# A scoring kernel with its buffers shared out anew: four staging slots and sixteen table pieces

## The edit

The two buffers have the same size, 1024 float32 per partition, and their sum stays 20. A load is issued sixteen pieces ahead in place of twelve, and ScalarE waits for the store four back in place of eight. Nothing else differs.

```diff
 PIECE, COLS = 1024, 512
 SPLITS = PIECE // COLS
 NPIECE = -(-ITEMS // PIECE)
-RING, STAGES = 12, 8
+RING, STAGES = 16, 4
```

## What the kernel has to compute

```python
item_emb = emb_table[seq]                            # 1024 x 200 x 128
u = (item_emb @ s_w + s_b).reshape(b, s, 4, 128).transpose(0, 2, 1, 3)
capsule_b = zeros(b, 4, s)
for _ in range(3):
    capsule_b = where(m == 0, -10000.0, capsule_b)
    c = softmax(capsule_b, axis=1)
    v = squash(einsum('bks,bksd->bkd', c, u))
    capsule_b = capsule_b + einsum('bksd,bkd->bks', u, v)
w = softmax(einsum('bd,bkd->bk', emb_table[seq[:, -1]], v), axis=-1)
score = einsum('bk,bkd->bd', w, v) @ emb_table.T     # 1024 x 100000
```

## Where the time went without the edit

| | |
|---|---|
| median of three runs | 2466.36 us (2465.69 to 2466.54) |
| the profiled execution | 2466.01 us, span 2464.2 us |
| TensorE matmul, share of the span | 92% |
| GpSimd, VectorE, ScalarE | 62%, 57%, 48% |
| queue of loads and stores (q1) | 647.52 MB, 69.5% of the DMA engines' span |
| gathers (q0) | 104.96 MB, 13.5% |
| chain that ended last | PE 63%, POOL 25%, issue 8%, DMA 2% |

### Its profile

One profiled execution on the slowest core, in us unless ns is written; L12 is line 12 of the kernel. 1 busy time (PEld: TensorE's weight loads), 2 busy tenths in 40 slices (PEclk: granted clock), 3 DMA queues, 4 the chain that ended last, 5 costly groups with the idle time before them and its releaser, 6 DMA issues.

```text
span 2464.2 us, 48702 instructions
## 1 busy us (share of the span) xinstructions
PE 2268.4 (92%) x18533; PEld 1253.0 (51%) x18533; DVE 1415.4 (57%) x4105; ACT 1186.5 (48%) x2210; POOL 1530.0 (62%) x1609
## 2 busy tenths in 40 slices
PE   3565579999999999999999999999999999999999
PEld 2444455555555555555555555555555554333333
DVE  4666676666666666666666666766666666000000
ACT  1111124444554455555555555555555554666665
POOL 7777777777777777777777777777777750000000
PEclk9667689999999999999999999999999999999999
DMA  5111149999999999999999899988999988999998
GB/s 177 53 53 53 53 135 347 371 370 366 323 323 379 364 333 329 329 347 354 330 328 326 305 327 325 325 302 304 323 326 327 325 322 308 390 417 417 417 417 346
DMA packets 230424, 755.60 MB, mean 307 GB/s; under 512 B 45744, under 2 KB 46000, under 8 KB 230192
## 3 DMA queue, kind: packets, MB, share of 16 engines
q1 hardware_dynamic: 178992, 647.52, 69.5%
q0 software_dynamic: 51200, 104.96, 13.5%
HBM read 342.70 MB, written 409.60 MB: 305 GB/s over the span
## 4 chain that ended last, share of the span: by engine, by line
PE 63%; POOL 25%; issue 8%; DMA 2%; DVE 1%; ACT 0%; ACTq 0%; DVEq 0%
PE sc_ps L376 44%; POOL emb L360 25%; PE a_ps L402 5%; PE l_ps L418 4%; PE et_ps L392 4%; DMA scores<-stage 2%; PE a_ps L460 1%; PE a_ps L472 1%; PE a_ps L406 1%; PE b_ps L476 1%; PE a_ps L457 1%; PE b_ps L466 1%; DMA emb<-table,idx 0%; ACT stage L510 0%; PE l_ps L431 0%
## 5 line engine op out<-in xcount | busy, mean ns | idle before, releaser
L360 POOL DMA_INDIRECT emb<-table,idx x1600 | 1529.1, 956 | 488.7 <-issue 487.0
L376 PE MATMUL sc_ps<-tab,final_t 128*128 128x512 f32 x3136 | 1513.0, 606 | 3.7 <-ACT stage L510 3.5
L510 ACT ACTIVATE stage<-sc_ps 128x512 f32<-128x512 f32 x1568 | 932.5, 595 | 734.3 <-PE sc_ps L376 727.9
L376 PEld LDWEIGHTS sc_ps<-tab,final_t 128*128 128x128 f32 x3136 | 517.7, 189 | 615.6 <-ACT stage L510 354.9
L526 ACT ACTIVATE emb_t<-et_ps 128x512 f32<-128x512 f32 (+1 forms) x448 | 243.0, 548 | 404.1 <-PE et_ps L392 403.8
L392 PE MATMUL et_ps<-const,emb 128*128 128x128 f32 x1600 | 257.4, 281 | 88.0 <-DMA emb<-table,idx 81.1
L392 PEld LDWEIGHTS et_ps<-const,emb 128*128 128x128 f32 x1600 | 193.4, 143 | 258.2 <-issue 165.1
L615 DVE TENSOR_REDUCE plain<-emb_t 128x16 f32<-128x512 f32 x384 | 263.4, 686 | 58.6 <-ACT emb_t L526 44.1
L402 PE MATMUL a_ps<-emb,cpad 128*32 128x129 f32 x6144 | 211.0, 289 | 2.5 <-DVE cpad L575 2.5
L418 PE MATMUL l_ps<-emb_t,q_pads 128*8 128x192 f32 x4096 | 192.7, 344 | 0.0
L402 PEld LDWEIGHTS a_ps<-emb,cpad 128*32 128x32 f32 x6144 | 180.3, 117 | 17.7 <-issue 10.7
(11 more groups left out here) (78 smaller groups left out, 1405.7 us busy)
## 6 DMA issues: line engine op xcount, KB each, us to landing
scores<-stage SPq DMA_DIRECT2D x776, 512.0 KB
tab<-table_t SPq DMA_DIRECT2D x448, 512.0 KB
emb<-table,idx POOLq DMA_INDIRECT x1600, 4.5
scores<-stage SPq DMA_DIRECT2D x8, 336.0 KB
tab<-table_t SPq DMA_DIRECT2D x4, 336.0 KB
idx<-index SPq DMA_DIRECT2D x1, 787.5 KB, 4.4
w_sb<-w SPq DMA_DIRECT2D x1, 256.0 KB, 4.9
wt_sb<-w_t SPq DMA_DIRECT2D x1, 256.0 KB, 5.0
```

The lines of the kernel that those rows point to most:

```text
L360: pool.indirect_dma_start(emb[b][:, t, 0:HID], None, table, bass.IndirectOffsetOnAxis(ap=idx[:, f, t:t + 1], axis=0),).then_inc(gathered[b ...
L376: nc.tensor.matmul(sc_ps[n % 2][:, 0:cols(q, c)], final_t[:, m * P:(m + 1) * P], tab[u % RING][:, c * COLS:c * COLS + cols(q, c)], start=T ...
L510: nc.scalar.activation(stage[store % STAGES][:, c * COLS:c * COLS + cols(q, c)], sc_ps[n % 2][:, 0:cols(q, c)], ACT.Copy).then_inc(copied, 1)
```

## A guess before measuring

The prediction took TensorE to set the pace, one queue's transfers close behind, and staging slots, not table loads, to bind. It summed 2466.4 + 7 (last stretch) + 8 (routing bodies) = 2481 us, 8 times in 10 between 2470 and 2500.

## On the chip

Change in run time: +0.69%.

With four staging slots and sixteen table pieces the kernel takes 2482.62 us (2480.9 to 2485.97, six runs), against 2466.45 us before in the same rounds: 1.0069 times, 95% interval 1.0059 to 1.0079, some 16 us slower. The profiled execution has a span of 2479.8 us in place of 2464.2 us.

A forecast was written before the change was run, and what follows sets the result against it.

The forecast's parts named there:

- 7 us for the stretch behind the routing: Last 314 us, no routing left: lost backlog of four slots stops TensorE before the last loads are through, +7 us.
- 8 us for the routing bodies: Routing bodies: stalls after bursts of products give 4 to 16 us, taken as 8 us.
- Four slots cover a store of 7.6 us, where stores took 14.6 us, so 7 us of backlog are lost.: Last stretch: a store takes 14.6 us, eight slots cover 15.2 us, four cover 7.6 us; 7.0 us now stops TensorE.
- The queue stays full either way, so the DMA rate holds.: Last stretch, DMA engines busy 99% at 403 GB/s: fewer slots leave the queue full and the transfer rate unchanged.
- 12 to 20 routing bodies lose 0.3 to 0.8 us each, 8 us in all.: Routing bodies: store latency 5 to 8 us against 6 to 8 us before its slot is wanted; 4 to 16 us.
- TensorE's 95% in this stretch: From 500 to 900 us: TensorE, busy 95%, sets the pace, with the DMA engines close behind at 94%.
- A longer ring removes nothing from the path.: Chain and waits of the end: no wait on a table piece stands there, so four more loads of headroom gain nothing.
- The other side, no change.: Last stretch and bursts: loads made ahead offset lost slots (5 us), four slots suffice, 2466 us; chance within 0.2% 0.10.

## Looking back

### Why the prediction was right in its time and wrong in its terms

The prediction gave 2481 us, 2470 to 2500, and the time is 2482.62 us. The sum came out by luck: of its two terms, 7 us for the stretch behind the routing and 8 us for the routing bodies, the first came to 16 us and the second to nothing.

**The main cause.** ScalarE may fill a staging slot only when the store that used it has landed, and with four slots that wait throttles the stretch behind the routing, where transfers and TensorE are both at their limits. The 132 MB that were moved there took 336 us in place of 320 us (393 in place of 413 GB/s), which is the 16 us. A kernel with four slots there alone, and eight before, took 2483.0 us, 17.4 us over the kernel before; one with four slots in the routing bodies alone took 2466.2 us, against 2465.6 us before. In the changed kernel that stretch has 41.8 us of waiting for a slot in place of 4.5 us, and 201 score instructions in 100 us in place of 210.

**Four slots cover a store of 7.6 us, where stores took 14.6 us, so 7 us of backlog are lost.** The mechanism was right, the reading of the row was not. 14.6 us is the longest store and comes near the end: before the change the median from issue to the last landing grew from 6.0 us (2102 to 2150 us) over 10.9 us (2250 to 2300 us) to 13.3 us (2350 to 2400 us). A store is moved in sixteen parts, and they drifted apart: from 2350 to 2400 us the first part landed after 6.6 us and the last after 13.3 us. After the change it was 3.9 and 5.8 us there, and the stores on the path took 6.4 to 8.7 us. So the slots did hold a backlog that grew to some 7 us. With scratch writes in the place of the table loads, which keeps the rate equal at 406 GB/s, four slots took 2476.4 us and eight 2467.8 us: 8.6 us. The size was about right for the slots alone. In the changed kernel the four loads made ahead paid for much of it in bytes: it had 2.3 MB less to move at 2102 us, and when the last 80 score instructions began, 11 MB were left to move where it had been 13 MB. How the 16 us divide between lost backlog and lower rate is therefore not settled.

**"The queue stays full either way, so the DMA rate holds."** This step failed. The share of the DMA engines fell only from 1.03 to 1.01, and yet they moved 396 GB/s in place of 417 from 2200 to 2300 us. The queue did not stay full. From 2150 to 2410 us the kernel before never had fewer than sixteen packets under way; with four slots there were fewer during 9% of the time, so that at least one of the sixteen engines was empty (8% to 9% in the three kernels with four slots there, 1% with six). By the program the next store waits for a slot, and the slot for the last of the sixteen parts of an earlier store; engines that are done with theirs get nothing new meanwhile. The packets were slower too, and that kept the share up. Between 2150 and 2410 us a packet of 4 KB took 160.1 ns in the mean before and 165.9 ns after: the median is 159 ns in both, but 2.5% of the packets took over 250 ns (407 ns in the mean) where 0.1% did before. With table reads replaced by writes, and four slots kept, it was 0.1% again. Slow packets and empty engines go together: of the packets that began while fewer than sixteen were under way 16% were slow, of the others 1.2%. In the kernel before from 900 to 1300 us, where the queue runs empty between bursts, it was 19% and 2.7%. So the last stretch cost 16 us and not 7.

The Trainium skill, "DMA: Bandwidth & Descriptors", section "Where 436 GB/s comes from", puts the fabric's ceiling at 435 GB/s and says that transfers between HBM and SBUF are bound by HBM, at about 358 GB/s a core. The 417 GB/s of this case are near the first figure and above the second, so the measurement decides: on this one core the second didn't bind.

**12 to 20 routing bodies lose 0.3 to 0.8 us each, 8 us in all.** That there would be stalls was right, and their number near it: 17 waits for a slot from 350 to 2102 us. But they took 1.4 us each in the mean, 23.8 us in all, above the 4 to 16 us of the prediction, and 21.4 us of it fell before 900 us. That they would add to the time was wrong. The stretch with the routing ended at 2102 us before and after. The critical chain after shows what set the pace early on:

```profile
957.17 1.11 POOL emb L360
964.83 0.99 POOL emb L360
976.12 7.28 DMA emb<-table,idx
985.18 2.67 PE sc_ps L376 x6
```

Up to some 980 us it goes through GpSimd's gathers, and only then through TensorE; before the change it left the gathers at 858 us. Up to then GpSimd works without a pause for a buffer (303.4 us busy from 500 to 900 us, the rest between issues), and a TensorE that was held up finds its gathered rows sooner: its waits for them from 500 to 900 us (weight loads and matmuls) fell from 27.5 + 17.9 us to 21.1 + 11.3 us, 13 us less, while 11.0 us of waiting for a slot came. Later, where TensorE sets the pace, four slots were nearly enough: 2.4 us of waiting from 900 to 2102 us, with stores that took 5.3 us in the median. The prediction read TensorE's 95% in this stretch as its pace, and did not count that 25% of the chain before lay in the gathers.

**A longer ring removes nothing from the path.** No wait for a table piece stands in either trace, and the measured worth of the ring can't be told from nothing. With twelve pieces and four slots the kernel took 2484.5 us, 1.9 us more than with sixteen and four, within the spread of the runs. The step left out that loads share the queue with the stores: the changed kernel had 2.3 MB less to move at 2102 us, which at 417 GB/s would be 5.5 us (an estimate). Whether the ring was worth nothing or some 4 us the runs don't decide.

**The other side, no change.** It needed two things: loads made ahead that pay for the lost slots, and bursts that four slots can bear. The first came by the bytes of the two traces, 132 MB up to the last 80 score instructions in both; the lower rate defeated it.

### What to carry to other kernels

Staging slots are priced where transfers and compute both run at their limit, not where most waits stand: 29.8 us of slot waits in a part paced by another engine cost nothing, and 41.8 us in the last stretch cost 16 us. Before slots are given up, hold the latency of a store in the full queue against slots x time of a piece (up to 14.6 us against 4 x 1.9 us here), and don't expect the cost to go by the number of slots: with the sum of buffers kept at twenty, six slots cost 3.9 us, four 16 us. Take the latency over the whole stretch and not from one store: here it grew from 6 to 13 us. And look at GB/s beside the DMA share, since a share of 1.01 can hide slow packets and engines that run empty.

### What the runs showed of the hardware

A short queue of stores and table loads mixed moved 392 to 400 GB/s where a long one moved 417, at DMA shares of 1.01 to 1.03: with four slots 2.5% to 3.2% of the 4 KB packets took over 250 ns, and fewer than sixteen packets were under way during 8% to 9% of the time, in place of never. With writes alone the rate was 406 GB/s at four slots and at eight, with 0.1% such packets, but 164 ns for a packet in the mean in place of 160. Six slots kept 416 to 417 GB/s up to 2350 us and fell to 407 GB/s after it, with 1.3% of slow packets there.

That the latency of a read shows when its engine has run empty fits this. With reads in the queue 16% to 24% of the packets that began while fewer than sixteen were under way were slow, in all six-slot and four-slot kernels; with writes in their place and four slots it was 0.8%. The traces don't say which packet is a read, nor on which engine it ran, so the cause isn't shown.

With eight slots and table loads in the queue the sixteen parts of one store drifted apart: the last landed 2.1 us after the first from 2102 to 2200 us, and 6.7 us after it from 2350 to 2400 us (medians); with four slots it stayed at 1.5 to 1.8 us, and with eight slots and scratch writes in place of the loads at 1.2 to 1.9 us.
